# Moving the value products of the last four units of each attention group

**Profiler page.** How to read it: one execution, slowest core, us unless ns; L and a number is a source line. 1 busy time by engine, 2 the same in 40 slices (tenths; PEclk the granted TensorE clock), 3 DMA queues, 4 the chain that set the end, 5 groups by cost and what they waited for, 6 DMA issues and landing times.

```text
span 722.4 us, 17506 instructions
## 1 busy us (share of the span) xinstructions
PE 675.4 (93%) x5560; PEld 418.9 (58%) x5561; DVE 566.7 (78%) x1761; ACT 421.7 (58%) x876; POOL 315.2 (44%) x446
## 2 busy tenths in 40 slices
PE   8599999999999999999999999989899999999970
PEld 7465344344344344434344434345899999999970
DVE  6877999999999988989988989961576666666635
ACT  4276777777777777767777777757323333333320
POOL 2251563563233675565565565441233333333330
PEclk9699999999999999999999999989999999999995
DMA  8680664563644443555443534312522222222219
GB/s 199 169 217 2 134 134 94 181 132 92 192 114 116 131 116 99 145 133 132 126 117 98 143 85 133 132 41 44 105 45 51 50 48 55 44 50 53 48 34 348
DMA packets 115108, 79.13 MB, mean 110 GB/s; under 512 B 59697, under 2 KB 99121, under 8 KB 114913
## 3 DMA queue, kind: packets, MB, share of 16 engines
q1 hardware_dynamic: 108368, 65.00, 36.9%
q0 software_dynamic: 4608, 9.71, 4.1%
q10 hardware_dynamic: 2064, 3.58, 1.7%
HBM read 45.00 MB, written 32.84 MB: 108 GB/s over the span
## 4 chain that ended last, share of the span: by engine, by line
PE 75%; DMA 7%; POOL 6%; issue 4%; DVE 3%; ACT 2%; SPq 2%; DVEq 0%; POOLq 0%; ACTq 0%
PE ps L1368 16%; PE ps L1506 16%; PE ps L1415 15%; PE ps L1397 15%; PE ps L1516 8%; POOL prob_sb L735 3%; DMA weights<-in_L_attn_x 2%; PE ps L1315 2%; DMA xn_all<-routed 2%; DMA qs<-mt 1%; ACT prob_sb L875 1%; POOL slots L715 1%; PE ps L1302 1%; DMA row_meta<-slots 1%; PE ps L1429 1%
## 5 line engine op out<-in xcount | busy, mean ns | idle before, releaser
L875 ACT ACTIVATE prob_sb<-ps 128x512 f32<-128x512 f32 (+1 forms) x608 | 305.9, 576 | 114.9 <-PE ps L1397 88.8
L1145 DVE CUSTOM_DVE_ANT_0 junk<-ps,causal_sb 128x256 bf16<-128x256 f32 (+3 forms) x512 | 220.3, 484 | 33.2 <-PE ps L1368 29.5
L1397 PE MATMUL ps<-qs,ks 103*128 103x128 bf16 (+4 forms) x1152 | 225.4, 275 | 2.5 <-DMA qs<-mt 1.3
L1368 PE MATMUL ps<-ks,qs 75*128 75x512 bf16 (+3 forms) x768 | 224.0, 329 | 2.3 <-DMA ks<-alibi_parts 1.7
L1415 PE MATMUL ps<-prob_sb,vs 128*32 128x512 f32 (+3 forms) x1536 | 157.8, 498 | 5.4 <-POOL prob_sb L735 5.3
L735 POOL TENSOR_SCALAR_AFFINE_SELECT prob_sb<-prob_sb 128x512 f32<-128x512 f32 x128 | 86.2, 686 | 175.6 <-ACT prob_sb L875 175.6
L1150 DVE TENSOR_REDUCE mx<-ps 128x1 f32<-128x512 f32 x256 | 157.8, 680 | 5.4 <-PE ps L1368 5.0
L1368 PEld LDWEIGHTS ps<-ks,qs 75*128 75x128 bf16 x768 | 70.1, 98 | 125.5 <-DVE mx L1150 44.1
L1506 PE MATMUL ps<-row_out_all,qs 128*128 128x128 f32 x1136 | 138.6, 275 | 2.8 <-DVE qs L1179 2.7
L1397 PEld LDWEIGHTS ps<-qs,ks 78*128 78x128 bf16 (+1 forms) x1152 | 100.8, 98 | 65.9 <-ACT prob_sb L875 10.3
L1506 PEld LDWEIGHTS ps<-row_out_all,qs 128*128 128x128 f32 x1136 | 132.5, 192 | 3.5 <-DVE qs L1179 3.2
(11 more groups left out here) (145 smaller groups left out, 406.0 us busy)
## 6 DMA issues: line engine op xcount, KB each, us to landing
qs<-q_split SPq DMA_DIRECT2D x96, 96.0 KB
ks<-k_split SPq DMA_DIRECT2D x96, 96.0 KB
results<-ot SPq DMA_DIRECT2D x32, 256.0 KB, 2.4
slots<-padrow SPq DMA_DIRECT2D x9, 520.0 KB, 7.7
row_x<-slots SPq DMA_DIRECT2D x144, 32.0 KB
q_split<-attn SPq DMA_DIRECT2D x10, 256.0 KB, 3.6
weights<-in_L_ffn_Wg SPq DMA_DIRECT2D x8, 256.0 KB
weights<-in_L_ffn_Wu SPq DMA_DIRECT2D x8, 256.0 KB
```

The costliest lines, as they stand in the source:

```text
L875: nc.scalar.activation(prob[u % PROBS][:, h:h + heads, 0:n], ps[:, score_bank(g, j), 0:heads * n].rearrange("p (c t) -> p c t", c=heads), ...
L1145: ins = nc.vector.tensor_tensor_reduce(out=junk[bank][:, k * n:(k + 1) * n], in0=src, in1=causal_sb[:, HALF - n:HALF], scale=1.0, scalar=N ...
L1368: last = nc.tensor.matmul(ps[:, bank_of("chunk", g, i), k * n:(k + 1) * n], qs[g % 2][0:ROW_MAX, qt // QT, h + k, (qt % QT) * P:(qt % QT + ...
L1397: last = nc.tensor.matmul(ps[:, score_bank(g, j), k * n + lo - q0:k * n + hi - q0], ks[g % 2][0:rows, kt // QT, h + k, (kt % QT) * P:(kt % ...
```

**Starting point.**

| What | Value |
| --- | --- |
| Median of 3 runs | 726.27 us (723.58 to 727.0) |
| Profiled execution: own time, span | 724.15 us, 722.4 us |
| Busy: PE, DVE (VectorE), ACT (ScalarE), POOL (GpSimd) | 93%, 78%, 58%, 44% |
| Mean granted clock of TensorE, of full speed | 0.97 |
| Products, line 1415: matmuls, busy | 1536, 157.8 us |

**Task.**

```python
xn = _layernorm(x, axis=-1)
...
attn = jnp.einsum('bhqd,bhkd->bhqk', q, k) * scale
attn = attn + alibi
attn = jnp.where(causal, attn, jnp.finfo(x.dtype).min)
p = jax.nn.softmax(attn, axis=-1)
out = jnp.einsum('bhqk,bhkd->bhqd', p, v).transpose(0, 2, 1, 3).reshape(b, t, c)
...
h = jax.nn.silu(g) * u
eo = jnp.einsum('neh,ehc->nec', h, Wd) * DEPTH_SCALE
out = jnp.einsum('ne,nec->nc', combine, eo)
...
x = x + attn_ref(xn, ...) + ffn_ref(xn, ...)
```

**Modification.** Unit 8 moves from behind fill 37 to behind fill 34, unit 9 stays at 37, and unit 10 moves to 40, the third fill of the next group, where unit 11 already stood.

```diff
-PRODUCTS_AT = (5, 7, 10, 14, 18, 23, 27, 31, 37, 37, 37, 40)
+PRODUCTS_AT = (5, 7, 10, 14, 18, 23, 27, 31, 34, 37, 40, 40)
```

**Predicted.** TensorE was taken to set the pace through the attention stage. Visits at +3.7 us less 1.0 us of mask waits gave +2.7 us, so 729.0 us, with a range of 725.8 to 732.2 us.

**Outcome.** New time over old: 1.0078, so slower.

The changed kernel took 730.65 us (median of 20 runs, 726.86 to 735.9) against 725.33 us of the kernel before (20 runs, 721.22 to 728.19): ratio 1.0078, 95% interval 1.0057 to 1.0100, so slower by 4 to 7 us. The profiled execution took 729.86 us, with a span of 728.1 us where that of before was 722.4.

What follows compares the result with a forecast made beforehand.

Steps and rivals of the forecast that it cites:

- One more visit costs 0.23 us whatever its columns, 3.7 us over 16 groups.: TensorE, value products: one visit more per group costs 0.13 us fixed plus 0.10 ahead, about 0.23; 3.7 us over 16 groups.
- ScalarE's stop goes and gives nothing by itself.: Next group's exponentials: ScalarE's 1.52 us wait for the first late unit goes; TensorE wasn't waiting there, so alone no gain.
- Waits give back 1.0 us.: Next group's first units: GpSimd masks earlier, returning about 1 us of TensorE's 5.3 us of mask waits in four places.

**Why the prediction held its direction and missed the size.**

The kernel became slower by 5.3 us (730.65 against 725.33 us), and the main cause is the third visit of TensorE to the value products in each group: 0.24 us each, about 3.8 us over 16 groups. The prediction said slower by 2.7 us, to 729.0 us, and "within 0.5%" was its likeliest class; the measured loss is 0.78%. That 729.0 lies near 730.65 is in part luck: it was reckoned from 726.27 us, the median of three runs, and from the 725.33 us of twenty the same sum gives 728.0.

- **One more visit costs 0.23 us whatever its columns, 3.7 us over 16 groups.** This held. Matched quiet groups took 26.28 us before and 26.59 us after. With unit 10 moved but the visits kept at two, the group took 26.28; with three visits and the transposition of the joined maxima one fill later, so that nothing is waited for, it took 26.52. And of two kernels with unit 11 taken out of the next group, the one with unit 8 in a visit of its own took 26.48 us and the one with all four units in one visit 26.24. A visit is 0.24 us: 0.15 us that it holds TensorE apart from its columns, and about 0.10 ahead of it. The Trainium skill, page "TensorEngine Tiling (Array Packing)", section "Key Properties", says that a change of tiling mode drains TensorE; the products use 32-column tiles (128\*32 in the rows) between matmuls of 128 columns, and the fixed part in the trace agrees with that, though no run here split it into a drain and other parts.
- **ScalarE's stop goes and gives nothing by itself.** Held. ScalarE waited 23.9 us in 15 groups for the products before and not after, and quiet groups became no shorter for it. With unit 8 moved early and the other three in one visit, ScalarE's stop was gone too and the kernel was no faster than before (ratio 1.0036).
- **Waits give back 1.0 us.** This is the step that failed, and its way with it: that earlier exponentials let GpSimd mask sooner, and that TensorE gets the mask waits back. The mask waits did fall, from 5.3 to 2.3 us. But with unit 8 moved early and the other three behind fill 37 they were 5.8 us, and with only unit 10 moved, into the next group, 2.1, so it is the late unit 10 that removes them. The three that went stood in groups in which VectorE multiplies a finished batch. Before, that multiplication started 0.08 us ahead of the mask, which then took 2.48 us; after, the mask started 0.06 us ahead and took 0.63, and the multiplication 2.52 in place of 2.05. TensorE then stopped for VectorE's row maxima instead, about 1.0 us in such a group, and the group grew by a visit's price all the same (27.42 to 27.66 us). Waits for joined maxima came on top: 1.6 us in three groups, and some 0.06 us in a quiet group, as only 0.79 us of products are left behind fill 37 where there were 2.07. With a 512 KB read moved out of the way of the keys in both kernels, 14 groups took 375.6 us before the change and 379.5 after: 3.4 of the 3.9 us are 14 visits, and the waits added some 0.5 us where 1.0 were to come back. The prediction had no term for VectorE, whose time to catch up lay in TensorE's own stops, for the mask and for the three units.
- **The clock was not in the sum.** In the profile of the changed kernel TensorE waited 2.74 us for keys at 311.4 us, and behind that it ran at half clock (1.2 GHz) until about 323; in the profile before the same wait was 1.04 us, and no fall came behind it. The mean granted clock over the runs was 0.9657, against 0.9673 and 0.9694 of the kernel before in two sets of runs on one chip. The slope among the 20 runs of the changed kernel is 0.77 us for 0.001, which makes 1.2 to 2.8 us. With a 512 KB read moved out of the way of the keys, the changed kernel rose to 0.9695 and took 726.73 us, and the kernel before with the same move 722.77 us at 0.9698. The 4.0 us between these two are the price of visits with its small waits. The other 1.3 us of the 5.3 would be the keys and the clock, but each of these ratios is good to 0.2 or 0.3% only, 1.5 to 2 us, so this part isn't shown. The Trainium skill, page "TensorE: Matmul & The Clock Gate", section "HAM oscillation — how this bites in real kernels", tells how waits for DMA let the clock fall; the half clock behind the 2.74 us wait agrees in kind.

What stays open: why the wait for keys is longer when unit 10 stands in the next group. TensorE then comes to the next group's keys somewhat sooner (the stop behind fill 37 is 1.65 or 0.79 us where it was 2.07), but the wait grew by 1.2 to 1.7 us, more than that, and there is one profile of each kernel.

The two kernels that took unit 11 out of the next group show how narrow such a test can be. All four units in one visit saved its price, but TensorE then stood for ScalarE's copy of the finished sums, and the time was that of before (ratio 0.9994).

**What to carry to other kernels.**

Where small matmuls of another tile shape are wedged into a dense stream, price each visit as well as its columns, from two visits of different length in the trace, and gather the work into few visits. A long stop of the busiest engine is also the time in which its partners catch up: before cutting it, look at how late the next thing that it needs is finished, here 1.11 us ahead before and 0.06 us after. Compare the granted clock over all runs beside the times, since one wait at the wrong place can cost the wait and a slow stretch behind it. And where a wait goes, time the whole group around it: here a mask wait of 1.06 us went, and its time was spent on another engine's lateness.

**What was not expected of the hardware.**

Where GpSimd's mask and VectorE's multiplication of 1024 columns met, which of them started first decided which one took longer. Where the multiplication was first by 0.07 to 0.14 us, the mask took 2.4 to 2.5 us where most masks took 0.63; where the mask was first by some 0.06 us, it took 0.63, and the multiplication 2.5 us in place of 2.05. That holds in all 24 such places of the eight profiles. No run shows why.

A wait of about the same length did not always bring the clock down. Behind the 2.74 us wait in the changed kernel TensorE ran at 0.50; behind one of 2.26 us for the mask, at the end of the same trace, it stayed at 1.00, as these stretches of it show (485 to 488.2 holds the wait):

```profile
485.00:488.20 3.20, 0.99 (x11) 0.80 (x10) 3.20 (x4) 1.05 (x2) 3.06 (x5) 1.00 0.03 5
488.20:491.00 2.80, 2.54 (x22) 0.87 (x23) 2.31 (x2) 1.21 (x3) 1.17 (x2) 1.00 0.27 98
```

and in the kernel before, 2.10 us for the mask brought it down:

```profile
478.40:480.60 2.20, 0.10 (x5) 0.02 (x3) 1.86 (x3) 0.60 (x1) 2.06 (x5) 1.00 0.02 6
480.60:484.00 3.40, 3.40 (x19) 0.62 (x19) 0.00 (x0) 1.57 (x3) 1.10 (x2) 0.56 0.22 81
```

Runs of one kernel spread by 7 to 9 us here, and the granted clock goes with them: among the 20 runs of the changed kernel, a mean clock of 0.971 goes with spans near 725 us, and 0.960 with 734.1 us. It is likely that such falls are what differs from run to run, but only the profiled runs show where the clock fell.
